# A fused attention and LoRA-gate layer: the last three tiles get instruction lists of their own, and TensorE gets unread products at both ends

### What is the reference?

```python
# x: (32, 512, 256) f32; 16 query heads on 4 key heads of 64, window 128
def attn(x):
    q, k, v = rmsnorm(x @ wq.T) * q_norm_w, rmsnorm(x @ wk.T) * k_norm_w, x @ wv.T
    scores = einsum("bqhd,bkhd->bhqk", q, k) / sqrt(64)
    mask = (i >= j) & (i - j < 128)
    return (softmax(where(mask, scores, -inf)) @ v) @ wo.T
def ffn(x):                                   # 8 experts of rank 16
    gate = softmax(x @ gate_w.T)
    t = einsum("nh,erh->ner", x, lora_U)
    return x @ weight.T + einsum("ne,eor,ner->no", gate, lora_V, t) / 16
x = x + attn(layernorm(x))
x = x + ffn(layernorm(x))
```

### What was edited?

Steps 0 to 18 stay as they were. The ScalarE and TensorE steps 19 to 21, and the VectorE steps 19 to 22, are replaced by one `last_tiles()` each, which names every piece for tiles 13, 14 and 15 (a, b, c) in an order of its own. The ffn output of tile 14 uses bank 5, the others bank 6. TensorE gets products of the identity with itself, which nobody reads: 30 ahead of step 0, 5 behind step 0's transposes, and 16 in `last_tiles`.

```diff
@@ -138,11 +138,23 @@
         B_Q, B_QT = (5, 7), (1, 5)
         B_S = ((5, 7), (1, 6), (3, 2), (0, 4))
         B_PT = (3, 4, 5, 1)
-        B_O, B_HT, B_FFN, B_TGT = 4, 7, 6, 3
+        B_O, B_HT, B_TGT = 4, 7, 3
 
 
         B_Y = 0
-        g_neg, g_exp = ps[:, B_FFN, FFN_OUT:FFN_OUT + 1], ps[:, B_FFN, FFN_OUT + EXPERTS:FFN_OUT + 2 * EXPERTS]
+
+        def ffn_bank(T):
+
+            return 5 if T == TILES - 2 else 6
+
+        def ffn_of(T, begin, end):
+            return ps[:, ffn_bank(T), begin:end]
+
+        def gate_max_raw(T):
+            return ffn_of(T, FFN_OUT, FFN_OUT + 1)
+
+        def gate_exps(T):
+            return ffn_of(T, FFN_OUT + EXPERTS, FFN_OUT + 2 * EXPERTS)
 
         s_w, s_nwl = [sem(f"weight{n}_loaded") for n in range(WEIGHT_PARTS)], sem("norm_weights_loaded")
         s_const, s_mask, s_nw = (sem(n) for n in ("constants_set", "masks_set", "norm_product_set"))
...
@@ -497,8 +509,20 @@
                 store_qT(T - 1, 1)
                 store_probs(T - 2, 1)
 
-            for T in range(0, TILES + 6):
+            def last_tiles():
+                a, b, c = TILES - 3, TILES - 2, TILES - 1
+                high_h(b)
+                gate_exp(a)
+                high_tg(a)
+                high_h(c)
+                gate_exp(b)
+                high_tg(b)
+                gate_exp(c)
+                high_tg(c)
+
+            for T in range(0, TILES + 3):
                 step(T)
+            last_tiles()
 
         @block.vector
         def _(dve):
...
@@ VectorE @@
-                    nc.vector.scalar_tensor_tensor(ob[:, T % 2], ps[:, B_FFN, 0:DIM], h_rstd[:, T % DEEP], x1[:, T % DEEP], ALU.mult, ALU.add).then_inc(s_ob, 1)
+                    nc.vector.scalar_tensor_tensor(ob[:, T % 2], ffn_of(T, 0, DIM), h_rstd[:, T % DEEP], x1[:, T % DEEP], ALU.mult, ALU.add).then_inc(s_ob, 1)
...
@@ -764,8 +788,49 @@
                     low_o_weights(0)
                 eps_squares(T)
 
-            for T in range(0, TILES + 7):
+            def last_tiles():
+                a, b, c = TILES - 3, TILES - 2, TILES - 1
+                low_h(a)
+                add_x(b)
+                add_x1(a - 1)
+                h_statistics(b)
+                h_mean_and_var(b)
+                centre_h(b)
+                low_y(c, 0)
+                low_y(c, 1)
+                h_var_eps(b)
+                gate_max(a)
+                gate_max_normed(a)
+                low_h(b)
+                gate_inverse(a)
+                gate_share(a)
+                gate_t(a)
+                low_tg(a)
+                add_x(c)
+                h_statistics(c)
+                h_mean_and_var(c)
+                centre_h(c)
+                h_var_eps(c)
+                add_x1(a)
+                gate_max(b)
+                gate_max_normed(b)
+                low_h(c)
+                gate_inverse(b)
+                gate_share(b)
+                gate_t(b)
+                gate_max(c)
+                gate_max_normed(c)
+                low_tg(b)
+                gate_inverse(c)
+                gate_share(c)
+                gate_t(c)
+                add_x1(b)
+                low_tg(c)
+                add_x1(c)
+
+            for T in range(0, TILES + 3):
                 step(T)
+            last_tiles()
 
         @block.tensor
         def _(pe):
...
@@ -891,9 +956,47 @@
                 pe.wait_ge(s_ttl, done(T))
                 if T == 0:
                     pe.wait_ge(s_wl[W_V], 1)
-                three(ps[:, B_FFN, 0:DIM], tgT_h[:, T % 2], tgT_l[:, T % 2], wv_h[:, 0], wv_l[:, 0], False, True, onto_ended=True).then_inc(s_lv, 1)
+                three(ffn_of(T, 0, DIM), tgT_h[:, T % 2], tgT_l[:, T % 2], wv_h[:, 0], wv_l[:, 0], False, True, onto_ended=True).then_inc(s_lv, 1)
+
+            def keep_busy(n, bank=B_Q[0]):
+
+
+                for _ in range(n):
+                    nc.tensor.matmul(ps[:, bank, 0:P], ident[:], ident[:], start=True, stop=True)
+
+            def last_tiles():
+
+                a, b, c = TILES - 3, TILES - 2, TILES - 1
+                freed(pe, (s_ob, a - 1))
+                project_ffn(a)
+                freed(pe, (s_htl, a))
+                transpose_h(b)
+                keep_busy(3)
+                freed(pe, (s_x1, b))
+                project_out(c, 0)
+                freed(pe, (s_yl[1], c))
+                transpose_tg(a)
+                project_out(c, 1)
+                add_lora(a)
+                freed(pe, (s_ps[2], c))
+                project_ffn(b)
+                freed(pe, (s_htl, b))
+                transpose_h(c)
+                keep_busy(3, B_Y)
+                freed(pe, (s_ob, a))
+                project_ffn(c)
+                freed(pe, (s_ttl, a))
+                transpose_tg(b)
+                keep_busy(2, B_Y)
+                add_lora(b)
+                keep_busy(3, B_Y)
+                freed(pe, (s_ttl, b))
+                transpose_tg(c)
+                keep_busy(2, B_Y)
+                add_lora(c)
 
             pe.wait_ge(s_const, CONSTANTS)
+            keep_busy(30)
 
             def step(T):
                 if live(T - 1):
@@ -958,6 +1061,8 @@
                     project_out(T - 4, 1)
                 if live(T - 6):
                     add_lora(T - 6)
+                if T == 0:
+                    keep_busy(5)
                 if live(T):
                     freed(pe, (s_ps[2], T - 3), (s_mm[0], T - 2), (s_qT[1], T - 2), (s_qsq[0], T - 1))
                     project_q(T, 0)
```

More of the change, by code:

```diff
@@ L454, in gate_exp @@
                     act.wait_ge(s_gmax, done(T))
-                    nc.scalar.activation(g_exp, ps[:, B_FFN, DIM + ER:FFN_OUT], ACT.Exp, bias=g_negmax[:, T % DEEP], scale=h_rstd[:, T % DEEP], accum_out=g_den[:, T % DEEP]).then_inc(s_gexp, 1)
+                    nc.scalar.activation(gate_exps(T), ffn_of(T, DIM + ER, FFN_OUT), ACT.Exp, bias=g_negmax[:, T % DEEP], scale=h_rstd[:, T % DEEP], accum_out=g_den[:, T % DEEP]).then_inc(s_gexp, 1)
             def high_tg(T):
@@ L664, in gate_max @@
                     dve.wait_ge(s_ffn, done(T))
-                    nc.vector.tensor_reduce(g_neg, ps[:, B_FFN, DIM + ER:FFN_OUT], AX.X, ALU.max, negate=True).then_inc(s_gneg, 1)
+                    nc.vector.tensor_reduce(gate_max_raw(T), ffn_of(T, DIM + ER, FFN_OUT), AX.X, ALU.max, negate=True).then_inc(s_gneg, 1)
             def gate_max_normed(T):
@@ L670, in gate_max_normed @@
                     dve.wait_ge(s_hrstd, done(T))
-                    nc.vector.tensor_tensor(g_negmax[:, T % DEEP], g_neg, h_rstd[:, T % DEEP], ALU.mult).then_inc(s_gmax, 1)
+                    nc.vector.tensor_tensor(g_negmax[:, T % DEEP], gate_max_raw(T), h_rstd[:, T % DEEP], ALU.mult).then_inc(s_gmax, 1)
             def gate_inverse(T):
@@ L680, in gate_share @@
                     dve.wait_ge(s_grd, done(T))
-                    nc.vector.tensor_tensor(gate[:, T % DEEP], g_exp, g_rden[:, T % DEEP].to_broadcast([P, EXPERTS]), ALU.mult).then_inc(s_gate, 1)
+                    nc.vector.tensor_tensor(gate[:, T % DEEP], gate_exps(T), g_rden[:, T % DEEP].to_broadcast([P, EXPERTS]), ALU.mult).then_inc(s_gate, 1)
             def gate_t(T):
@@ L687, in gate_t @@
                         dve.wait_ge(s_tt, done(T - 2))
-                    nc.vector.tensor_tensor(tg[:, T % 2], ps[:, B_FFN, DIM:DIM + ER].rearrange("p (e r) -> p e r", e=EXPERTS),
+                    nc.vector.tensor_tensor(tg[:, T % 2], ffn_of(T, DIM, DIM + ER).rearrange("p (e r) -> p e r", e=EXPERTS),
                                             gate[:, T % DEEP].unsqueeze(2).to_broadcast([P, EXPERTS, RANK]), ALU.mult).then_inc(s_tg, 1)
@@ L882, in project_ffn @@
                 for c in range(KC):
-                    last = three(ps[:, B_FFN, 0:FFN_OUT], hT_h[:, T % 2, c], hT_l[:, T % 2, c], wffn_h[:, c], wffn_l[:, c], c == 0, c == KC - 1)
+                    last = three(ffn_of(T, 0, FFN_OUT), hT_h[:, T % 2, c], hT_l[:, T % 2, c], wffn_h[:, c], wffn_l[:, c], c == 0, c == KC - 1)
                 last.then_inc(s_ffn, 1)
```

### Where does the old version spend its time?

The page is one execution under the profiler, slowest core; times in us unless marked ns, Lnnn a source line. Parts: engine busy times, 40 slices in busy tenths (PEclk is TensorE's granted clock), DMA queues, the critical chain, the costliest instruction groups (busy, mean ns, idle before and its releaser), DMA issues.

```text
span 313.9 us, 9112 instructions; the slowest of 8 cores (311.9 to 313.9 us)
## 1 busy us (share of the span) xinstructions
PE 288.2 (92%) x2848; PEld 252.6 (80%) x2848; DVE 213.8 (68%) x1010; ACT 243.0 (77%) x840; POOL 210.5 (67%) x253
## 2 busy tenths in 40 slices
PE   0488999999999999999999999999999999999853
PEld 0366778889898989898898989898998989899842
DVE  5568868576756767786757767686757757675542
ACT  3389999888978888888878888888878788795210
POOL 5077999868868585858777695858777795625000
PEclk9999999999999999999999999999999999999985
DMA  5931100101001020201011031101010010100000
GB/s 149 278 126 23 31 3 1 42 14 33 3 19 36 0 70 1 68 4 52 2 34 38 0 92 31 34 2 36 18 32 23 1 53 2 37 17 3 19 29 21
DMA packets 11567, 11.61 MB, mean 37 GB/s; under 512 B 1664, under 2 KB 10752, under 8 KB 11520
## 3 DMA queue, kind: packets, MB, share of 16 engines
q1 hardware_dynamic: 11520, 11.03, 12.1%
HBM read 5.25 MB, written 2.10 MB: 23 GB/s over the span
## 4 chain that ended last, share of the span: by engine, by line
PE 81%; POOL 5%; DVE 4%; issue 3%; DMA 2%; ACT 2%; SPq 1%; POOLq 0%; ACTq 0%
PE ps L774 14%; PE ps L776 13%; PE ps L775 13%; PE ps L819 10%; PE ps L852 10%; PE ps L828 8%; PE ps L780 8%; PE ps L860 3%; DMA w_plain<-w_qkv 2%; PE ps L837 2%; POOL q_r L267 2%; POOL soft L298 1%; ACT soft L416 1%; POOL q_raw L274 1%; DVE soft L597 1%
## 5 line engine op out<-in xcount | busy, mean ns | idle before, releaser
L416 ACT ACTIVATE soft<-soft,neg_max 128x160 f32<-128x160 f32 (+4 forms) x256 | 102.1, 409 | 9.6 <-DVE neg_max L597 9.6
L298 POOL TENSOR_TENSOR soft<-soft,rden 128x512 f32<-128x512 f32 x64 | 66.5, 1041 | 33.3 <-DVE rden L604 33.3
L597 DVE CUSTOM_DVE_ANT_0 soft<-ps,mask_band 128x160 f32<-128x160 f32 (+4 forms) x256 | 58.6, 299 | 18.8 <-PE ps L819 18.8
L267 POOL TENSOR_TENSOR q_r<-q_ms,minus_half 128x8 f32<-128x8 f32 x32 | 52.8, 1650 | 5.0 <-DVE q_ms L580 4.9
L416 ACT ACTIVATION_READ_ACCUMULATOR soft<-soft,neg_max 128x1 f32 x256 | 50.5, 197 | 0.0
L427 ACT ACTIVATE w_plain<-ps 128x512 f32<-128x512 f32 x64 | 37.7, 598 | 11.3 <-PE ps L828 11.3
L774 PE MATMUL ps<-wqkv_h,xT_h 128*128 128x512 f32 x96 | 41.6, 433 | 3.5 <-DVE xT_l L548 3.5
L774 PE MATMUL ps<-wo_h,yT_h 128*128 128x256 f32 x128 | 38.7, 303 | 0.9 <-DVE yT_l L627 0.9
L828 PE MATMUL ps<-ident,soft 128*128 128x128 f32 x256 | 38.5, 273 | 0.7 <-POOL soft L298 0.7
L819 PE MATMUL ps<-kT,qT 64*128 64x160 f32 (+4 forms) x512 | 38.0, 297 | 0.7 <-ACT kT L383 0.6
L776 PE MATMUL ps<-wqkv_l,xT_h 128*128 128x512 f32 x96 | 38.6, 402 | 0.0
(11 more groups left out here) (97 smaller groups left out, 646.3 us busy)
## 6 DMA issues: line engine op xcount, KB each, us to landing
v_skew<-v_own SPq DMA_DIRECT2D x28, 96.0 KB, 2.2
xs<-x SPq DMA_DIRECT2D x16, 128.0 KB, 3.0
out<-ob SPq DMA_DIRECT2D x16, 128.0 KB, 1.9
w_plain<-w_qkv SPq DMA_DIRECT2D x2, 512.0 KB, 8.1
w_plain<-w_o SPq DMA_DIRECT2D x1, 1024.0 KB, 13.1
v_skew<-v_own SPq DMA_DIRECT2D x28, 32.0 KB, 1.9
w_plain<-w_qkv SPq DMA_DIRECT2D x2, 256.0 KB, 4.0
w_plain<-w_ffn SPq DMA_DIRECT2D x1, 392.0 KB, 10.5
```

The lines of the kernel that those rows point to most:

```text
L267: pool.tensor_tensor(q_r[:, T % DEEP, c], q_ms[:, T % DEEP, c], minus_half[:, 0:8], ALU.pow).then_inc(s_qr[n], 1)
L298: pool.tensor_tensor(chunk, chunk, rden[:, T % DEEP, g].unsqueeze(3).to_broadcast([P, 2, 2, P]), ALU.mult).then_inc(s_pn[g], 1)
L416: last = nc.scalar.activation(probs, probs, ACT.Exp, bias=neg_max[:, T % DEEP, g, half, i:i + 1], scale=-1.0, accum_out=den[:, T % DEEP, g ...
L597: last = nc.vector.tensor_tensor_reduce(soft_of(T, g, half)[:, SPAN * i + begin:SPAN * (i + 1)], ps[:, B_S[g][half], 2 * P * i + begin:2 * ...
```

### How fast was the old version?

| | before |
|---|---|
| median of 3 runs | 316.51 us (316.13 to 316.68) |
| profiled execution, its own time | 315.79 us |
| its span, slowest core | 313.9 us (all cores 311.9 to 313.9) |
| TensorE matmuls busy | 288.2 us, 92% |
| ScalarE, VectorE, GpSimd busy | 243.0, 213.8, 210.5 us |
| output stores: count, KB each, issue to landing | 16, 128.0 KB, 1.9 us |

### Faster or slower?

The kernel now needs 1.8% less time.

The changed kernel takes 310.55 us (median). Against the kernel before, 316.49 us in the same comparison, the ratio is 0.9817, 95% interval 0.9801 to 0.9833: about 5.8 us or 1.8% faster. The profiled execution took 310.46 us; its slowest core, 5, has a span of 308.7 us (313.9 before), and the eight cores lie between 307.2 and 308.7 us.

The account below looks back on a forecast made before the run. TensorE was taken as busy nearly all the time in the middle, unchanged there, and waiting at both ends, where alone the change acts: 316.5 - 5.0 (tail) - 0.8 (start) = 310.7 us, range 309.3 to 312.6 us.

Parts of the forecast that it names:

- 5.0 us for the tail: Tail: ffn of tile 15 3.9 us earlier, 1.8 us less by the clock, perhaps 0.5 us more by interleaving; about 5.0 us saved.
- 0.8 us for the start: Start: 30 fillers warm TensorE, the chain moves up about 1.2 us; counted as 0.8 us, since it may be cold again.
- Tile 15's centring and its ffn no longer wait for tile 14: Tail: centring of tile 15 ends near 299.6 us, its ffn starts near 301.1 us instead of 304.96, 3.9 us earlier.
- Behind the ffn, 1.8 us less by the clock and 0.5 us more by interleaving: Tail after tile 15's ffn starts: ffn products 1.15 instead of 2.35 us, low-rank 0.45 instead of 1.0; interleaving costs perhaps 0.5.
- 4 us saved if the clock still falls: Tail: the saving is 4 us instead of about 5.0 us if the fillers do not keep the clock up.
- The 30 products fit ahead of the first transposes, and a warm first projection gives up to 1.2 us, counted as 0.8: Start: fillers run between constants (2.3 us) and first transposes (9.38 us); the chain through GpSimd's powers moves up about 1.2 us.
- The way to the slower side: Start: unread products cost 0.6 us each, 30 end near 20 us, first projection some 8 us late; 319.5 us, slower 0.03.

### Why was the prediction right, and which of its steps were not?

The time forecast was 310.7 us; measured were 310.55 us. The main cause is the tail: from the start of tile 15's last attention products to the start of the last addition it fell from 18.5 to 14.2 us on average over the cores, and from 19.16 us on the slowest core before to 14.26 us on the slowest core after. The lists of their own and the second bank, put in together, account for 3.1 us of the average: with the clock full in both kernels, the old order takes 17.27 us and the new one 14.17 us. The other 1.3 us are the clock, which no longer falls. In the kernel's time, as ratios with an uncertainty of nearly 0.2% each: unread products put into the old tail alone save 0.63% (2.0 us), lists and bank the next 0.86%, the products at the start 0.34%. Together 1.83%. This split holds for this order of the steps only. Lists and bank without any unread products in the tail already have 14.20 us, all of the 4.3 us; the 13 products then give 0.44% of the kernel's time and nothing of the average tail.

The forecast was 5.0 us for the tail and 0.8 us for the start. In the two profiled executions the slowest cores show 4.90 and 0.44 us, and the times of these executions differ by 5.33 us (315.79 to 310.46); the medians differ by 5.94 us, as the kernel before took 0.3 to 0.9 us more in its other executions. So the hit within 0.2 us is in part luck, and errors in single steps cancelled.

**Tile 15's centring and its ffn no longer wait for tile 14.** Right. Forecast was an ffn at 301.1 us; it started at 301.03. But 0.4 us of that is the earlier start: measured from the last attention it starts at 9.4 us, where the forecast's figures give 9.0. The forecast named the late centring and the bank side by side and did not say that neither pays alone. With the new lists but one bank the tail is 17.32 us, no better than the old order at full clock; with two banks in the old order it is 16.70 us (by estimate about 16.1 without unread products that stood in the way there). One chain has to be free of both.

**Behind the ffn, 1.8 us less by the clock and 0.5 us more by interleaving.** The sum came out: from the start of tile 15's ffn to the end of the last addition it is 5.33 us, forecast 5.4, before 6.74. Both terms were too large, and that cancelled. From the start of the ffn to the start of the last addition the slowest core before takes 6.26 us, the old order at full clock 4.75 us and the new order 4.85 us: 1.5 us by the clock and 0.1 us by interleaving. The six ffn products of tile 15 take 1.31 us at full clock, not 1.15.

The credit was wrong too. The forecast gave the 1.8 us to the unread products ("4 us saved if the clock still falls"). With those products taken out, the six ffn products of tile 15 still ran at full clock on every core, and the tail was 14.20 us on average, 14.51 at worst. The likely reason is that the waits are shorter, since that kernel has no other help against the fall; no run varies the waits alone. In the old order, where TensorE was busy 2.39 of 5 us in the stretch in which the clock fell, the same kind of products were worth 1.3 us of tail. They are not useless in the new one: without them the clock fell behind the ffn on some cores, and the kernel was 0.44% slower. Only up to 0.3 us of that is in the tail; the rest lies in part behind the last addition on two cores, and its cause is open.

**The 30 products fit ahead of the first transposes, and a warm first projection gives up to 1.2 us, counted as 0.8.** The first half failed. An unread product costs 0.43 us at first and 0.22 us at full rate, double a transpose (0.22 us for two of them). Thirty of them ended between 10.6 and 12.1 us, not by 9.38, and the transposes stood behind them: on the slowest core tile 0 was centred at 7.89 us and transposed at 12.00.

The second half held in direction, but was counted on too few products. The first six query products took 1.50 us on every core, not 2.73; the slow stretch before covers nine, which take 4.01 us before and 2.19 us after on the slowest cores, a gain of 1.8 us. The late start costs 0.84 us of it. The tenth product is thus 0.98 us earlier, and the last attention 0.44 us: the middle did not carry all of it on. Taking the start products out costs 1.1 us of the kernel's time, as the latest core loses most (292.73 against 291.39 us). With 22 products instead of 30 the last attention comes at 289.95 us on average instead of 290.99, and the ratio is 0.9798 instead of 0.9817, with overlapping intervals; part of the overrun is left. The forecast's 0.8 us had about the right size by luck, from a picture that was wrong in one half.

**The way to the slower side**, products at 0.6 us each that delay the first projection by 8 us: they cost 0.43 us at most, and the projection started 0.8 us later on the slowest core.

### What carries over to other kernels?

A pipeline in steps drains at the pace of its fixed order: give the last tiles lists of their own, and give them a second buffer in the same edit, since here the lists gained nothing without the buffer and the buffer little without the lists (17.3 us with the lists alone, 16.7 us with the bank alone, 14.2 us with both). Count unread products by the time of one in the slow state, 0.43 us here, and end them before the first real operand arrives; here 30 were too many, 22 still held the transposes up on six cores, and fewer were not tried. Judge such a change on the slowest core: products that gained 0.3 us on the mean core gained 1.1 us in the metric.

### What did the runs show of the hardware that was not expected?

The granted clock of the windows reads 1.00 in the first 16 us of the kernel before, though 512-column products start 0.43 us apart there and 0.235 us apart from 16.5 us on. The cold start has to be read from the spacing of products; in the tail the column did show the fall (0.82, 0.50).

When TensorE speeds up differs by core though its work is the same. In the changed kernel all cores start the unread products at about 2.35 us; cores 0, 1 and 6 are at full rate from the stretch of 6 to 7 us, cores 3, 4 and 5 only from 8 to 9 or 9 to 10 us. This spread goes straight into the spread of the transposes (10.6 to 12.1 us). The Trainium skill, "TensorE: Matmul & The Clock Gate", section "What's actually happening", says that the throttled state is the default, that activity releases it to the full 2.4 GHz, and that the number of cold matmuls varies between runs of one kernel. The trace agrees, if cores are taken for runs: 0.43 us a product becomes 0.22 under the unread products alone, after different counts. The halved time is what shows the two levels here, not the granted clock of the windows.

The fall of the clock in the tail is as uneven. In the kernel before, two cores of eight kept the mean clock at 0.996 and had tails of 17.26 us; the other six, at 0.981 to 0.986, had 18.8 to 19.3 us. With the unread products in the same order all eight had 17.26 to 17.30 us.
